# Moving the bias and bound of delta, and the D x term, off VectorE in a state-space scan

**Profile.** One profiled execution on the slowest core, in us unless ns is written; L12 is line 12 of the kernel. 1 busy time (PEld: TensorE's weight loads), 2 busy tenths in 40 slices (PEclk: granted clock), 3 DMA queues, 4 the chain that ended last, 5 costly groups with the idle time before them and its releaser, 6 DMA issues.

```text
span 2168.8 us, 31174 instructions; the slowest of 8 cores (2153.8 to 2168.8 us)
## 1 busy us (share of the span) xinstructions
PE 1587.2 (73%) x9253; PEld 721.9 (33%) x9379; DVE 1698.5 (78%) x1554; ACT 1088.2 (50%) x1638; POOL 1181.6 (54%) x562
## 2 busy tenths in 40 slices
PE   1214667666666664577787888788779999999999
PEld 0112343333333332333342222222223444464444
DVE  6885999999999996699997788789884888882111
ACT  1545666665555552445445788999981333330000
POOL 5147888888888885054455555555652555551000
PEclk8556878878878987688996687889987999999999
DMA  5326011013001003868643333336657333237543
GB/s 158 118 78 97 20 31 30 20 47 91 20 20 40 20 20 99 183 160 182 178 118 89 91 103 98 103 100 134 163 133 143 78 78 78 55 66 173 152 131 95
DMA packets 251654, 205.68 MB, mean 95 GB/s; under 512 B 158433, under 2 KB 207138, under 8 KB 251362
## 3 DMA queue, kind: packets, MB, share of 16 engines
q1 hardware_dynamic: 229698, 193.81, 33.8%
q0 software_dynamic: 20928, 8.72, 3.5%
q10 hardware_dynamic: 864, 1.15, 0.2%
HBM read 112.68 MB, written 58.26 MB: 79 GB/s over the span
## 4 chain that ended last, share of the span: by engine, by line
PE 34%; DVE 23%; issue 11%; ACT 9%; DVEq 9%; DMA 5%; POOL 5%; SPq 2%; POOLq 2%; ACTq 1%
DVE h_s L698 12%; PE ps L1393 9%; PE ps L1507 7%; ACT prob L1259 4%; POOL hc_s L712 3%; PE ps L1169 3%; PE ps L1190 3%; PE ps L1498 3%; DVEq L767 2%; DVEq L739 2%; DVEq L1049 2%; ACT dA_s L628 2%; PE ps L1193 2%; DMA swp<-raw 2%; POOLq L209 2%
## 5 line engine op out<-in xcount | busy, mean ns | idle before, releaser
L712 POOL TENSOR_TENSOR hc_s<-h_s,C_b 128x1024 bf16<-128x1024 f32 x256 | 549.8, 2148 | 114.9 <-DVE h_s L698 89.1
L1259 ACT ACTIVATE prob<-ps,shf_s 128x512 bf16<-128x512 f32 (+3 forms) x640 | 352.0, 658 | 42.9 <-PE ps L1173 29.3
L628 ACT ACTIVATE dA_s<-delta_b,w_acol 128x1024 bf16<-128x1024 bf16 x256 | 291.3, 1141 | 136.2 <-DVE h_s L698 135.2
L536 PE MATMUL ps<-diag,uT_s 128*128 128x128 bf16 x2048 | 187.4, 245 | 211.1 <-DVE h_s L698 208.8
L787 POOL TENSOR_TENSOR q_w<-q_r,q_ns 128x1024 bf16<-128x1024 f32 (+1 forms) x132 | 249.0, 1886 | 165.3 <-DVE q_r L770 164.5
L751 POOL TENSOR_TENSOR q_v<-q_v,q_rs 128x1024 f32<-128x1024 f32 (+1 forms) x84 | 204.8, 2438 | 242.1 <-DVE q_rs L743 242.0
L698 DVE TENSOR_TENSOR_SCAN h_s<-dA_s,carry,ps 128x1024 f32<-128x1024 bf16 x128 | 289.6, 2324 | 8.4 <-PE ps L536 8.0
L698 DVE TENSOR_TENSOR_SCAN h_s<-dA_s,ps 128x1024 f32<-128x1024 bf16 x128 | 282.9, 2265 | 15.7 <-PE ps L536 14.7
L536 PEld LDWEIGHTS ps<-diag,uT_s 128*128 128x128 bf16 x2048 | 147.4, 110 | 335.9 <-issue 333.0
L770 DVE SCALAR_TENSOR_TENSOR q_r<-q_sq,q_v 128x1024 f32<-128x1024 f32 (+1 forms) x84 | 191.9, 2284 | 12.6 <-issue 1.0
L1169 PE MATMUL ps<-qT,kT 64*128 64x512 bf16 (+3 forms) x640 | 133.6, 409 | 80.1 <-ACT prob L1259 73.4
(11 more groups left out here) (139 smaller groups left out, 2416.6 us busy)
## 6 DMA issues: line engine op xcount, KB each, us to landing
q_v<-w_gate SPq DMA_DIRECT2D x22, 512.0 KB, 3.8
q_v<-w_up SPq DMA_DIRECT2D x22, 512.0 KB, 3.8
hq_scr<-q_w SPq DMA_DIRECT2D x40, 256.0 KB, 2.1
xa<-x SPq DMA_DIRECT2D x16, 512.0 KB, 8.6
C_b<-c_scr SPq DMA_DIRECT2D x32, 256.0 KB, 7.6
xp_s<-x SPq DMA_DIRECT2D x16, 512.0 KB, 4.1
x_scr<-xp_s SPq DMA_DIRECT2D x16, 512.0 KB, 3.4
xc<-x_scr SPq DMA_DIRECT2D x16, 512.0 KB, 11.1
```

The source lines that it names most:

```text
L536: mm = pe.matmul(P.ps[:, at:at + 128], slot(P.t["uT_s"], u % 2, HF)[:, j * 128:(j + 1) * 128], P.t[f"diag{u // 8}"][:, (n * 8 + j) * 128:( ...
L628: act.activation(slot(t["dA_s"], s % 3, HF), slot(t["delta_b"], u % 2, HF), Act.Exp, scale=t["w_acol"][:, dc * 16 + n:dc * 16 + n + 1]).th ...
L712: pool.tensor_tensor(slot(P.t["hc_s"], s % 5, HF), slot(P.t["h_s"], s % 3, HF), slot(P.t["C_b"], n, HF), Alu.mult).then_inc(P.sem("sc_hc"), 1)
L1259: act.activation(slot(P.t["prob"], (2 * V + hh) % 8, 512)[:, lo:512], P.bank(2 * (V % 2) + hh)[:, lo:512], Act.Exp, bias=P.t["shf_s"][:, c ...
```

**Starting point.**

| what | before |
|---|---|
| measured time, median of 3 | 2171.47 us |
| span of the profiled execution (slowest core) | 2168.8 us |
| the scan, first to last recurrence start | 185.7 to 835.1 us |
| VectorE busy in the span | 1698.5 us (78%) |
| TensorE / ScalarE / GpSimd busy in the span | 1587.2 / 1088.2 / 1181.6 us |
| recurrence (L698), second half, mean of one | 2324 ns |
| ScalarE Exp (L599) and Ln (L603) for delta | 1040 and 1057 ns |
| ScalarE copy of the turned u (L610) | 1012 ns |
| VectorE residual (L673) and u (L657), first half | 1192 and 791 ns |
| TensorE, eight transposes of the unit's result (L520), one unit | 1.91 us |

**Reference program.**

```python
xn = layernorm(x)
xp = xn @ W_xproj.T                       # 64 + 16 + 16 columns
delta = softplus(xp[..., :64] @ W_dt.T + b_dt)
B, C = xp[..., 64:80], xp[..., 80:]
A = -exp(A_log)                           # 1024 x 16
# per token t, channel d, state n:
h = h * exp(delta_t * A) + x_t * delta_t * B_t
y_t = sum over n of h * C_t
x = x + (y + xn * D) + ffn0(xn)           # ffn0: W_real, W_imag from G1, G2
```

**Modification.** ScalarE now takes the projection from PSUM. VectorE turns the bias b into 88 - b once; a Relu with scale -1 gives max(88 - b - p, 0), and the Exp that follows gets scale -1 and bias 88, so that it sees min(p + b, 88). D is split once into three bf16 parts whose sum is exact; ScalarE writes each part on a 128x128 diagonal tile per unit, and TensorE adds the three products with x into banks 4 and 5 in step 13 of the unit. ScalarE copies the finished sum out of PSUM after dA of step 4 of the next unit. The two VectorE functions that did this are gone, as is VectorE's wait for delta of the next unit ahead of the sum.

```diff
--- before.py
+++ after.py
@@ -31,7 +31,7 @@
 TURN_LO = TWO_PI - TURN_HI
 TO_WHOLE = 1.5 * 2.0 ** 23
 PI_LOW = 3.1415925
-CONST_VALS = [1e-5, -0.5, math.pi / 2, -1.0, 1.0, 2.0, 0.0, 1e-30]
+CONST_VALS = [1e-5, -0.5, math.pi / 2, -1.0, 1.0, 88.0, 0.0, 1e-30]
 
 
 def host_constants():
@@ -138,6 +138,9 @@
     ("th", 128, T, F32, 145 * K), ("kt", 128, T, F32, 153 * K), ("red", 128, 2 * T, F32, 161 * K),
     ("cosb", 128, 2 * T, BF16, 177 * K), ("sinb", 128, 2 * T, BF16, 185 * K), ("nsinb", 128, 2 * T, BF16, 193 * K),
 
+    ("w_dhi", 128, 8, F32, 12096), ("w_dmi", 128, 8, F32, 12128), ("w_dlo", 128, 8, F32, 12160),
+    ("w_dhb", 128, 8, BF16, 12192), ("diag_d", 128, 6 * 128, BF16, 9344),
+
     ("diag0", 128, 16 * HF, BF16, 44 * K), ("xp_s", 128, 2 * HF, F32, 76 * K), ("diag1", 128, 16 * HF, BF16, 100 * K),
     ("C_b", 128, 16 * HF, BF16, 132 * K), ("h_s", 128, 3 * HF, F32, 164 * K), ("dA_s", 128, 3 * HF, BF16, 176 * K),
     ("hc_s", 128, 5 * HF, BF16, 182 * K), ("u_b", 128, HF, BF16, 192 * K), ("uT_s", 128, 2 * HF, BF16, 194 * K),
@@ -566,6 +569,16 @@
                   P.t["xnT"][:, ic * T + hf * HF + k * 512:ic * T + hf * HF + (k + 1) * 512], start=False, stop=False)
 
 
+def scan_skip(P, pe, u):
+
+    hf, dc = u // 8, u % 8
+    pe.wait_ge(P.sem("diag_d_done"), 3 * u + 3)
+    for i in range(3):
+        for k in range(2):
+            pe.matmul(P.bank(4 + k), slot(P.t["diag_d"], 3 * (u % 2) + i, 128),
+                      P.t["xnT"][:, dc * T + hf * HF + k * 512:dc * T + hf * HF + (k + 1) * 512], start=False, stop=False)
+
+
 def scan_tensor(P, pe):
     scan_dt(P, pe, 0)
     scan_uT(P, pe, 0)
@@ -586,6 +599,8 @@
             scan_uT(P, pe, u + 1)
         if 4 <= n < 12:
             scan_tt(P, pe, u, n - 4)
+        if n == 13:
+            scan_skip(P, pe, u)
         if n != 2 and s >= 2:
             scan_sum(P, pe, s - 2)
     scan_sum(P, pe, 254)
@@ -595,12 +610,36 @@
 
 def scan_delta(P, act, u):
 
-    act.wait_ge(P.sem("dt_pre"), u + 1)
-    act.activation(P.t["dz_s"][:], P.t["dz_s"][:], Act.Exp)
+    act.wait_ge(P.sem("dt_mm"), u + 1)
+    if u == 0:
+        act.wait_ge(P.sem("bdt_done"), 1)
+    if u >= 2:
+        act.wait_ge(P.sem("sc_zt"), u - 1)
+    act.activation(P.t["dz_s"][:], P.bank(6, 2), Act.Relu, bias=P.t["w_bdt"][:, u % 8:u % 8 + 1],
+                   scale=-1.0).then_inc(P.sem("dt_pre"), 1)
+    act.drain()
+    act.activation(P.t["dz_s"][:], P.t["dz_s"][:], Act.Exp, bias=88.0, scale=-1.0)
     act.drain()
     if u >= 2:
         act.wait_ge(P.sem("sc_u"), u - 1)
     act.activation(slot(P.t["delta_b"], u % 2, HF), P.t["dz_s"][:], Act.Ln, bias=1.0).then_inc(P.sem("dt_delta"), 1)
+
+
+def scan_z(P, act, u):
+
+    act.wait_ge(P.sem("sc_sum"), 16 * (u + 1))
+    act.copy(P.t["dz_s"][:], P.bank(4, 2)).then_inc(P.sem("sc_z"), 1)
+
+
+def d_tiles(P, act, u):
+
+    if u == 0:
+        act.wait_ge(P.sem("d_split"), 1)
+    if u >= 2:
+        act.wait_ge(P.sem("sc_sum"), 16 * (u - 1))
+    for i, tile in enumerate(("w_dhi", "w_dmi", "w_dlo")):
+        act.activation(slot(P.t["diag_d"], 3 * (u % 2) + i, 128), P.t["c_identb"][:], Act.Copy,
+                       scale=P.t[tile][:, u % 8:u % 8 + 1]).then_inc(P.sem("diag_d_done"), 1)
 
 
 def scan_uT_evict(P, act, u):
@@ -627,10 +666,15 @@
             act.wait_ge(P.sem("sc_scan"), s - 2)
         act.activation(slot(t["dA_s"], s % 3, HF), slot(t["delta_b"], u % 2, HF), Act.Exp,
                        scale=t["w_acol"][:, dc * 16 + n:dc * 16 + n + 1]).then_inc(P.sem("sc_dA"), 1)
+        if n == 4 and u >= 1:
+            scan_z(P, act, u - 1)
+        if n == 6:
+            d_tiles(P, act, u)
         if 2 <= s < 130:
             scan_carry(P, act, s - 2)
         if s < 128:
             diag_tile(P, act, 1, s).then_inc(P.sem("diag1_done"), 1)
+    scan_z(P, act, 15)
 
 
 def scan_carry(P, act, s):
@@ -639,14 +683,20 @@
              ).then_inc(P.sem("sc_carry"), 1)
 
 
-def scan_pre(P, dve, u):
-
-    dc = u % 8
-    dve.wait_ge(P.sem("dt_mm"), u + 1)
-    if u >= 2:
-        dve.wait_ge(P.sem("sc_zt"), u - 1)
-    dve.tensor_scalar(P.t["dz_s"][:], P.bank(6, 2), P.t["w_bdt"][:, dc:dc + 1], 88.0,
-                      Alu.add, Alu.min).then_inc(P.sem("dt_pre"), 1)
+def scan_consts(P, dve):
+
+    t = P.t
+    dve.tensor_scalar(t["w_bdt"][:], t["w_bdt"][:], -1.0, 88.0, Alu.mult, Alu.add).then_inc(P.sem("bdt_done"), 1)
+    src = "w_dcol"
+    for part, rest in (("w_dhi", "w_dlo"), ("w_dmi", "w_dlo")):
+        dve.tensor_copy(t["w_dhb"][:], t[src][:])
+        dve.drain()
+        dve.tensor_copy(t[part][:], t["w_dhb"][:])
+        dve.drain()
+        last = dve.tensor_tensor(t[rest][:], t[src][:], t[part][:], Alu.subtract)
+        dve.drain()
+        src = rest
+    last.then_inc(P.sem("d_split"), 1)
 
 
 def scan_u(P, dve, u):
@@ -658,14 +708,6 @@
                       P.t["xnT"][:, dc * T + hf * HF:dc * T + (hf + 1) * HF], Alu.mult).then_inc(P.sem("sc_u"), 1)
 
 
-def scan_z(P, dve, u):
-    hf, dc = u // 8, u % 8
-    dve.wait_ge(P.sem("sc_sum"), 16 * (u + 1))
-    dve.wait_ge(P.sem("dt_delta"), min(u + 2, 16))
-    dve.scalar_tensor_tensor(P.t["dz_s"][:], P.t["xnT"][:, dc * T + hf * HF:dc * T + (hf + 1) * HF],
-                             P.t["w_dcol"][:, dc:dc + 1], P.bank(4, 2), Alu.mult, Alu.add).then_inc(P.sem("sc_z"), 1)
-
-
 def scan_x2(P, dve, u):
     dve.wait_ge(P.sem("sc_zt"), u + 1)
     dve.wait_ge(P.sem(f"xp_in{u % 2}"), 16 * (u // 2 + 1))
@@ -675,17 +717,13 @@
 
 def scan_vector(P, dve):
     t = P.t
-    scan_pre(P, dve, 0)
+    scan_consts(P, dve)
     scan_u(P, dve, 0)
     for s in range(256):
         u, n = s // 16, s % 16
         dc = u % 8
-        if n == 3 and u >= 1:
-            scan_z(P, dve, u - 1)
         if n == 6 and u >= 1:
             scan_x2(P, dve, u - 1)
-        if n == 8 and u < 15:
-            scan_pre(P, dve, u + 1)
         if n == 12 and u < 15:
             scan_u(P, dve, u + 1)
         dve.wait_ge(P.sem("sc_dBx"), s + 1)
@@ -698,7 +736,6 @@
         dve.tensor_tensor_scan(slot(t["h_s"], s % 3, HF), slot(t["dA_s"], s % 3, HF), P.bank(2 * (s % 2), 2),
                                0.0 if u < 8 else t["carry"][:, dc * 16 + n:dc * 16 + n + 1],
                                Alu.mult, Alu.add).then_inc(P.sem("sc_scan"), 1)
-    scan_z(P, dve, 15)
     scan_x2(P, dve, 15)
```

**After the run.** Faster: a run takes 2.2% less time than it did.

The changed kernel takes 2122.95 us, median of four runs (2117.68 to 2124.35), where the kernel before takes 2171.14 us beside it: a ratio of 0.9777, with a 95% interval of 0.9758 to 0.9795. It is 48 us faster; 33 us were forecast.

What follows compares the result with a forecast made beforehand. The prediction took VectorE to set the scan's pace. Removing two instructions from 15 units saves 37.8 us, late matmuls give 4.5 back, net 33 us saved: 2138 us, range 2130 to 2151.

Steps and rivals of the forecast that it cites:

- VectorE sets the pace, GpSimd and ScalarE have room: In the scan: VectorE busy 39.38 of 41 us, GpSimd 2.15 us per step, ScalarE 27.11 of 41 us, gaining about 3.
- Two instructions of 1259 ns, 15 times on the path, 37.8 us: Between scans on VectorE: bias and bound, and the sum with D x, leave 15 units' path, saving 15 x 2.52 us.
- Six matmuls that arrive late at the lower clock give 4.5 us back: TensorE, step 13: about 1.6 us of matmuls mostly hides; late arrivals cost 0.3 us per unit, 15 times.
- The stall of 1.34 us ahead of the seventh recurrence stays: Behind TensorE's transposes, bias and sums: the 1.34 us hangs on the fourth scan's end, not on what is removed.
- The added matmuls might pull the clock down, for about 2215 us: TensorE's granted clock falls further and TensorE sets the pace, about 43.5 us per unit instead of 40.6; slower had chance 0.03.

**Why the prediction was wrong in size.**

The direction was right and the time was outside the range: 2138 us with 2130 to 2151 was forecast, 2123.0 measured. The main cause of the gain is that VectorE, which sets the pace of the scan, has two instructions fewer in each unit: without idle time the scan took 629.1 us before and 593.3 us after, 35.8 of the 48 us. What the forecast missed is 9.0 us of idle time that went too, from 18.9 to 9.9 us per core: TensorE's granted clock was at its lower level in fewer units, and with it went stalls that had been taken for fixed.

- **VectorE sets the pace, GpSimd and ScalarE have room: right.** The recurrence took 2264 ns against 2265, GpSimd's product 2151 ns in both. Relu, copy and three tiles cost ScalarE 1094 + 1013 + 3 x 386 ns = 3.3 us per unit (about 3 was forecast), and recurrences waited for dA 0.4 us per core before and 0.3 us after. The Trainium skill, "ScalarE: Activation LUTs", section "Table sets: the hidden batching unit", says that cheap functions such as relu and copy lie in every table set; the trace agrees: on core 0 either kernel has ten table loads in all, none from the first Exp for delta to the end of the scan, and ScalarE idled 0.0 us ahead of the Relu group.
- **Two instructions of 1259 ns, 15 times on the path, 37.8 us: the size was a little high.** The next recurrence starts 1.17 us after the start of such an instruction (in the kernel before the bias instruction below began at 408.65 and the recurrence behind it at 409.82 us), since ends overlap. 30 x 1.17 = 35.1 us. With the bias and bound alone moved, the scan without idle time fell from 629.1 to 612.3 us, 16.8; with D x alone, to 609.9, 19.2. Together 36.0, against 35.8 in one.

```profile
408.65 1.26 DVE L648 TENSOR_SCALAR dz_s<-ps,w_bdt 128x1024 f32<-128x1024 f32 x1
```

- **Six matmuls that arrive late at the lower clock give 4.5 us back: wrong.** No wait shows anything given back. The six took 1.4 us per unit (11.2 us in eight units); 1.6 were forecast, though three times the 0.59 us of a pair are 1.8. In the changed kernel TensorE idled 0.1 us before them, no recurrence but the seventh of a unit waited for TensorE, and the idle time of VectorE was lower with D x moved alone (10.8 us) than with the bias moved alone (15.1 us), where they don't exist.
- **The stall of 1.34 us ahead of the seventh recurrence stays: this is the step that failed.** It was read as a fixed length of TensorE's chain (transposes, bias, two sums, next product), released by the end of the fourth recurrence. How long the chain is goes by the granted clock. In each of the six kernels that keep this chain (before, changed, each part of the change alone, and the changed kernel with a useless VectorE instruction in either place), 720 units in all, every unit with the clock at or near its lower level (under 0.6 on average in the 5 us behind the first transpose) stalled, by 1.24 to 1.38 us on average, and no unit above it left VectorE idle for more than 0.05 us. Before the change 111 of 120 units were low, after it 58. So 17.2 us of these stalls became 9.1 (16.2 and 8.5 by the gaps alone, which is 7.7 of the 9.0 us; most of the other 1.3 are waits of the eighth recurrence, right behind the stalled one). With TensorE's work in another order, delta B x ahead of the sums, the stall was gone in all units of both kernels, though the clock was low in 95 and 71 of 120; the kernel before then took 2156.9 us (2166.7 in its old order beside it), the changed one 2108.2 us.
- **The added matmuls might pull the clock down, for about 2215 us: didn't happen.** Core means of the granted clock were 0.843 to 0.870 before and 0.857 to 0.870 after.

What decides where the clock is low is settled in part. With a useless VectorE instruction put ahead of the fourth recurrence of the changed kernel, the place where D x had stood, 77 units stalled (12.8 us per core); ahead of the ninth, 64 (10.4 us); with neither, 58. So the place ahead of the transposes counts more than the length of the unit, and the added matmuls are not what helped, as they were in all three. TensorE idled 2.4 to 2.9 us ahead of the chain's first product in the three kernels with an instruction ahead of the fourth recurrence, where 111, 75 and 77 units were low, and 1.2 to 1.6 us in the three without, where 58, 58 and 64 were. But units of both kinds were low at either length, and 111 against 75 is a difference at the same idle time, so that idle time is not the whole rule, and what else decides stays open. The Trainium skill, "TensorE: Matmul & The Clock Gate", section "HAM oscillation — how this bites in real kernels", tells of a kernel whose clock falls in each pass of its loop because TensorE waits for a transfer in each. The trace agrees in the pattern: stretches at 0.50 come back with the units (0.50 in the 5 us from 301 us on, 0.75 in those from 339 us on). It doesn't show that the cause is the same, as the waits here are for VectorE and no idle stretch of TensorE in the scan was longer than 2.9 us before the change and 1.9 us after.

Of the 48.2 us in all, then: 35.8 the two instructions, 9.0 idle time, and 3.4 outside the recurrences. Of these 3.4 the first recurrence gives 2.0 (it began at 183.0 us on average before, 181.0 after). The chain ahead of it is as long as it was (10.48 and 10.31 us from the projection, core 2 of both), and among the cores of the kernel before that start differs by 5 us, so it may be chance; but in the four kernels that hold the whole change it was 179.8 to 181.0 us and in the four others 181.8 to 183.0, so it stays open. From the last recurrence to the last residual instruction it took 9.6 us before and 9.0 after.

**What to carry to other kernels.**

A stall that looks the same in every unit can still be two-valued: before it is called fixed, look at the granted clock in its window and ask how long the chain would be at the other level. If the chain is TensorE's and only just too long, put the product that the bounding engine waits for ahead of the sums that are wanted later; here that took 10.3 us more off the scan of the changed kernel (603.2 to 592.9 us). The whole times, 2122.95 and 2108.2 us, are further apart, but stem from separate series of runs, in which the kernel before took 2171.1 and 2166.7 us. The same order cost the kernel before 6.8 us of a new wait elsewhere. The price of an instruction between two others on one engine is the distance of the starts, not its duration.

**What was not expected.**

- The granted clock made the difference between 1.3 us and 0 in the same chain of the same kernel: 5.86 us from first transpose to seventh recurrence at 0.50, 4.4 to 4.9 us where the clock was at 2.4 GHz for part or all of it and nothing waited. The eight transposes took 1.91 us at the lower level and 1.04 us at the higher.
- The same useless VectorE instruction, 1.28 us long on average, cost 1.6 us per unit in one place (the scan went from 603.2 to 627.3 us with it ahead of the fourth recurrence, in 15 units) and 1.35 us in another (623.5 us, ahead of the ninth).
- Six matmuls more per unit on TensorE, which was already busy for 27 to 29 of 41 us in units of the kernel before, cost no time that any wait shows.
